# Quantised feed-forward behind a three-layer tower: where moments, maxima, scaling and stores are done

**Profiler page.** How to read it: one execution, slowest core, us unless ns; L and a number is a source line. 1 busy time by engine, 2 the same in 40 slices (tenths; PEclk the granted TensorE clock), 3 DMA queues, 4 the chain that set the end, 5 groups by cost and what they waited for, 6 DMA issues and landing times. The chain is left out here.

```text
span 1468.3 us, 42772 instructions
## 1 busy us (share of the span) xinstructions
PE 1143.9 (78%) x15133; PEld 977.4 (67%) x15133; DVE 897.1 (61%) x2279; ACT 843.8 (57%) x1867; POOL 757.3 (52%) x932
## 2 busy tenths in 40 slices
PE   3776788888879996888888879987899998633660
PEld 2655677777768885677777768876788887512250
DVE  3542567777734444677777344435677777467986
ACT  2432467877744343677777533434677787542862
POOL 3332356767656551666766545533667676721030
PEclk9887789999989998999999779998999999855875
DMA  7442111221100001122122000001121222100002
GB/s 230 158 139 70 55 56 54 72 63 54 56 2 0 0 0 55 57 64 67 58 65 68 6 1 0 0 27 53 54 59 54 63 64 61 32 27 1 0 1 82
DMA packets 121009, 74.35 MB, mean 51 GB/s; under 512 B 14523, under 2 KB 117693, under 8 KB 120932
## 3 DMA queue, kind: packets, MB, share of 16 engines
q1 hardware_dynamic: 120932, 73.33, 16.8%
HBM read 51.09 MB, written 21.88 MB: 50 GB/s over the span
## 5 line engine op out<-in xcount | busy, mean ns | idle before, releaser
L488 POOL TENSOR_TENSOR prob_parts<-probs,prob_parts 128x352 f16<-128x352 f32 x384 | 324.1, 851 | 190.9 <-ACT prob_parts L616 190.4
L613 ACT ACTIVATE probs<-prob_scores 128x352 f32<-128x352 f32 (+1 forms) x576 | 277.1, 481 | 212.9 <-PE prob_scores L1181 208.7
L839 DVE TENSOR_REDUCE row_max<-max_scores 128x2 f32<-128x352 f32 x384 | 199.7, 521 | 157.2 <-PE max_scores L1151 156.0
L1181 PE MATMUL prob_scores<-qT,kT 128*128 128x176 f16 (+2 forms) x1152 | 187.4, 245 | 44.3 <-DMA qT<-offset_row 39.1
L491 POOL TENSOR_TENSOR prob_parts<-probs,prob_parts 128x384 f16<-128x384 f32 x192 | 173.9, 913 | 91.5 <-ACT prob_parts L619 88.9
L1151 PE MATMUL max_scores<-kT,qT 128*128 128x176 f16 (+2 forms) x1152 | 190.1, 248 | 16.2 <-DMA kT<-qk_saved 14.3
L616 ACT ACTIVATE prob_parts<-prob_scores 128x352 f16<-128x352 f32 x384 | 181.8, 473 | 0.0
L1104 PE MATMUL work<-xT,qkv_w 96*128 96x256 f16 (+1 forms) x864 | 135.3, 300 | 4.4 <-DVE xT L803 4.4
L514 POOL TENSOR_TENSOR pixel_parts<-hid,pixel_parts 128x490 f16<-128x490 f32 x96 | 113.9, 1214 | 45.9 <-DVE pixel_parts L936 45.9
L1202 PE MATMUL turn<-v,prob_parts 128*128 128x17 f16 x3168 | 123.3, 171 | 6.0 <-POOL prob_parts L488 3.0
L1202 PEld LDWEIGHTS turn<-v,prob_parts 128*128 128x128 f16 x3168 | 118.1, 96 | 14.7 <-POOL prob_parts L488 7.3
(11 more groups left out here) (227 smaller groups left out, 2292.2 us busy)
## 6 DMA issues: line engine op xcount, KB each, us to landing
qk_saved<-stage_hi SPq DMA_DIRECT2D x48, 192.0 KB, 2.1
qk_saved<-stage_lo SPq DMA_DIRECT2D x48, 192.0 KB, 2.3
qT<-qk_saved SPq DMA_DIRECT2D x144, 64.0 KB, 2.4
kT<-qk_saved SPq DMA_DIRECT2D x144, 64.0 KB, 2.6
pixels<-in_pixels SPq DMA_DIRECT2D x8, 768.0 KB, 5.0
hid<-in_pixels SPq DMA_DIRECT2D x8, 768.0 KB, 6.1
qT<-qk_saved SPq DMA_DIRECT2D x144, 32.0 KB, 1.8
kT<-qk_saved SPq DMA_DIRECT2D x144, 32.0 KB, 1.8
```

Source lines behind the costliest of these rows:

```text
L488: pool.tensor_tensor(local_view(lo), probs[hd % PB][:, 0:2 * WIDE].rearrange("p (a c) -> p a c", a=2), local_view(hi), ALU.subtract).then_ ...
L613: act.activation(probs[hd % PB][:, 0:width], scores[:, 0:width], ACT.Exp, scale=1 / SS).then_inc(exp_done, 1)
L839: dve.tensor_reduce(row_max[b][:, :, hd], scores[:, 0:2 * WIDE].rearrange("p (t k) -> p t k", t=2), AX.X, ALU.max).then_inc(max_done, 1)
L1181: last = pe.matmul(dst[:, at:at + w], lhsT=kT[b][:, hd, t * P:(t + 1) * P], rhs=qT[b][:, hd, q:q + w], start=(l < DEPTH), stop=True, skip_ ...
```

**Timings so far.**

- median of 3 runs: 1467.48 us (1461.39 to 1468.34)
- profiled execution: time / span: 1470.12 / 1468.3 us
- mean granted TensorE clock: 0.893
- busy over the span: PE 78%, DVE 61%, ACT 57%, POOL 52%
- SyncE's DMA queue: 73.33 MB in 120932 packets

**Task.**

```python
def ffn(x, w1, b1, w2, b2):
    cs = 2.0 ** round_ln(abs(x).max(axis=(0, 1)) ** 0.5 / abs(w1).max(axis=0) ** 0.5)
    xq = fq_act_asym(x / cs)                 # 8 bits, minimum and maximum over everything
    h = einsum('bnc,hc->bnh', xq, fq_weight(w1 * cs)) + b1
    hq = fq_act_sym(gelu(h))                 # 8 bits, largest magnitude over everything
    out = einsum('bnh,ch->bnc', hq, fq_weight(w2)) + b2
    return fq_act_asym(out)                  # minimum and maximum over everything
```

**Modification.**

- The mean and variance of the final `h` are taken by DVE at the end of each step of the causal layer, one image per step, into `last_moments`. `feed_forward` then makes the reciprocal roots and shifts of all 16 images with one operation each.
- The weight scaling of `w2` moves from image 6 to image 0 of the first stage.
- GELU reads two PSUM banks and handles four images per operation (24 instead of 48); the largest magnitude is reduced behind every GELU (24 reductions instead of 8).
- In the third stage ACT copies the PSUM result to SBUF, POOL multiplies by the scales, and DVE adds the bias and takes the maximum in one operation; the padding columns of `hq` are written by a small DVE operation per image instead of once by POOL. One maximum and one minimum per image instead of two of each.
- Half of the stores are issued by ACT's queue, three images behind its scaling.

```diff
+            def moments_of_result(n, b):                      # causal layer, DVE
+                dve.wait_ge(h_ready, count(stage, 1, n, 1))
+                dve.sem_inc(dve_passed, 1)
+                for t in range(2):
+                    dve.bn_stats(final_stats[b][:, t, :], h[:, n, t * D:(t + 1) * D]).then_inc(last_stats, 1)
+                dve.wait_ge(last_stats, count(0, 2, n, 2))
+                dve.sem_inc(dve_passed, 1)
+                for t in range(2):
+                    dve.bn_aggr(final_moments[b][:, t, :], final_stats[b][:, t, :]).then_inc(last_ready, 1)
+                dve.wait_ge(last_ready, count(0, 2, n, 2))
+                dve.tensor_copy(last_moments[:, n, :, :], final_moments[b][:, :, :])
...
                 if has_next:
                     set_max(next_one, 1 - b, 1)
+                if has_done and l == DEPTH:
+                    moments_of_result(done, 1 - b)
...
-            sp.dma_start(outs[n, P:N, :], result[0:N1, n, D:2 * D]).then_inc(stored, 16)
...
     @block.gpsimd
     def _(pool):
-        pool.memset(minus_half[:, :], -0.5)
-        pool.memset(eps[:, :], EPS)
+        pool.memset(minus_half[:, :, :], -0.5)
+        pool.memset(eps[:, :, :], EPS).then_inc(f_root_set, 1)
+        pool.wait_ge(f_root_set, 1)
+        pool.tensor_tensor(var_eps[:, :, :], last_moments[:, :, :, 1], eps[:, :, :], ALU.add).then_inc(f_var, 1)
+        pool.wait_ge(f_var, 1)
+        pool.tensor_tensor(rstd[:, :, :], var_eps[:, :, :], minus_half[:, :, :], ALU.pow).then_inc(f_rstd, 1)
         pool.memset(half[:, :], 0.5)
         pool.memset(magic[:, :], TWO23)
         pool.memset(ends[:, :, :], 0.0)
-        for b in range(2):
-            pool.memset(hq[b][:, :, N:NP], 0.0)
-            pool.memset(xq[b][:, :, :, :], 0.0)
+        for x in xq:                                          # four buffers instead of two
+            pool.memset(x[:, :, :, :], 0.0)
         pool.memset(w1qT[:, :, :], 0.0).then_inc(f_set, 1)
         pool.wait_ge(f_set, 1)
-        for n in range(IMAGES):
-            reciprocal_root(n, n % 2)
...
         for n in range(IMAGES):
-            pool.wait_ge(out_mult, n + 1)
-            pool.tensor_tensor(result[:, n, :], result[:, n, :], b2_row[:, :, :].rearrange("p t d -> p (t d)"),
-                               ALU.add).then_inc(out_ready, 1)
+            pool.wait_ge(out_copied, n + 1)
+            if n == 0:
+                pool.wait_ge(out_scaled, 2)
+            pool.tensor_tensor(result[:, n, :], result[:, n, :], out_row[:, :, :].rearrange("p t d -> p (t d)"),
+                               ALU.mult).then_inc(out_mult, 1)
...
     @block.scalar                                             # starts with act.wait_ge(f_set, 1), as before
-        for m in range(PAIRS):
+        for m in range(FOURS):
             gelu(m)
...
-        for n in range(IMAGES):
-            view = g[:, n, :, :]
-            act.activation(view, view, ACT.Identity, bias=magic[:, 0:1],
-                           scale=scale_inv[:, 1:2]).then_inc(h_scaled, 1)
+        for n in range(IMAGES + 3):
+            if within(n):
+                view = g[:, n, :, :]
+                act.activation(view, view, ACT.Identity, bias=magic[:, 0:1],
+                               scale=scale_inv[:, 1:2]).then_inc(h_scaled, 1)
+            if within(n - 3):
+                act.wait_ge(out_mm, n - 3 + 1)
+                act.activation(result[:, n - 3, :], banks[(n - 3) % 2][:, 0:2 * D], ACT.Copy).then_inc(out_copied, 1)
...
-        for n in range(IMAGES):
-            act.activation(result[:, n, :], result[:, n, :], ACT.Identity, bias=magic[:, 0:1],
-                           scale=scale_inv[:, 2:3]).then_inc(o_scaled, 1)
+        for n in range(IMAGES + 3):
+            if within(n):
+                act.activation(result[:, n, :], result[:, n, :], ACT.Identity, bias=magic[:, 0:1],
+                               scale=scale_inv[:, 2:3]).then_inc(o_scaled, 1)
+            if within(n - 3):
+                act.wait_ge(o_final, n - 3 + 1)
+                act.dma_start(outs[n - 3, P:N, :], result[0:N1, n - 3, D:2 * D]).then_inc(stored, 16)
...
     @block.vector
+        dve.wait_ge(f_rstd, 1)
+        dve.scalar_tensor_tensor(shift[:, :, :], last_moments[:, :, :, 0], -1.0, rstd[:, :, :], ALU.mult,
+                                 ALU.mult).then_inc(f_shift, 1)
         for n in range(IMAGES):
-            if within(n + 2):
-                norm_stats(n + 2, n % 2)
-                norm_shift(n + 2, n % 2)
-            if n == 6:
+            if n == 0:
                 w2_scaling()
             if n == 9:
                 w2_integers()
             y_ends_of(n)
...
-        for m in range(PAIRS):
-            if m + 2 < PAIRS:
-                x_quantise(m + 2)
-            g_end(m)
+        for m in range(FOURS):
+            for c in range(HC):
+                if c in (0, 2) and m + 1 < FOURS:
+                    x_quantise(2 * m + 2 + c // 2)
+                g_end(m, c)
...
         def h_integers(n, b):
             dve.wait_ge(h_scaled, n + 1)
             need(dve, out_mm, n - 1)
-            dve.tensor_scalar(hq[b][:, :, 0:N], g[:, n, :, :], TWO23, 127.0, ALU.subtract, ALU.min).then_inc(h_ints, 1)
+            dve.tensor_scalar(hq[b][:, :, 0:N], g[:, n, :, :], TWO23, 127.0, ALU.subtract, ALU.min)
+            dve.tensor_scalar(hq[b][:, :, N:NP], g[:, n, :, 0:NP - N], TWO23, 127.0, ALU.subtract,
+                              ALU.min).then_inc(h_ints, 1)
 
         def output(n):
-            dve.wait_ge(out_mm, n + 1)
-            dve.tensor_tensor(result[:, n, :], banks[n % 2][:, 0:2 * D], out_row[:, :, :].rearrange("p t d -> p (t d)"),
-                              ALU.mult).then_inc(out_mult, 1)
+            dve.wait_ge(out_mult, n + 1)
+            dve.tensor_tensor_reduce(result[:, n, :], result[:, n, :], b2_row[:, :, :].rearrange("p t d -> p (t d)"), 1.0,
+                                     -3.0e38, ALU.add, ALU.max, o_max[:, n:n + 1]).then_inc(out_ready, 1)
 
         def output_ends(n):
             dve.wait_ge(out_ready, n + 1)
-            view = result[:, n, :].rearrange("p (t d) -> p t d", t=2)
-            dve.tensor_reduce(o_max[:, :, n], view, AX.X, ALU.max)
-            dve.tensor_reduce(o_min[:, :, n], view, AX.X, ALU.min).then_inc(out_ended, 1)
+            dve.tensor_reduce(o_min[:, n:n + 1], result[:, n, :], AX.X, ALU.min).then_inc(out_ended, 1)
...
         for n in range(IMAGES):
             if within(n + 2):
                 h_integers(n + 2, n % 2)
+            output_ends(n)
             if within(n + 1):
                 output(n + 1)
-            output_ends(n)
```

More of the change, by code:

```diff
@@ L121, in build @@
         ident32 = keep.enter_context(nc.sbuf_tensor("ident32", [P, P], F32))
+        last_moments = keep.enter_context(nc.sbuf_tensor("last_moments", [P, IMAGES, 2, 2], F32))
         with ExitStack() as ctx:
-            tower(nc, ctx, keep, a, h, ident32)
+            tower(nc, ctx, keep, a, h, ident32, last_moments)
         if not only_tower:
             with ExitStack() as ctx:
-                feed_forward(nc, ctx, keep, a, h, ident32, out)
+                feed_forward(nc, ctx, keep, a, h, ident32, last_moments, out)
 def need(eng, sem, value):
@@ L163, in run_phases, with tower @@
         phase["run"]()
-def tower(nc, ctx, keep, a, h, ident32):
+def tower(nc, ctx, keep, a, h, ident32, last_moments):
     def sb(name, shape, dt):
@@ L204, in tower @@
     var_eps = [sb(f"var_eps{i}", [P, 2], F32) for i in range(2)]
+    final_stats = [sb(f"final_stats{i}", [P, 2, 6], F32) for i in range(2)]
+    final_moments = [sb(f"final_moments{i}", [P, 2, 2], F32) for i in range(2)]
     rstd = [sb(f"rstd{i}", [P, 2], F32) for i in range(2)]
@@ L263, in tower @@
     var_ready = sem("var_ready")
+    last_stats = sem("last_stats")
+    last_ready = sem("last_ready")
     rstd_ready = sem("rstd_ready")
@@ L1359, in _, with feed_forward @@
         run_phases(attention, mlp, start)
-def feed_forward(nc, ctx, keep, a, h, ident32, out):
+def feed_forward(nc, ctx, keep, a, h, ident32, last_moments, out):
     def sb(name, shape, dt):
@@ L1374, in feed_forward @@
     PAIRS = IMAGES // 2
+    FOURS = IMAGES // 4
     yT = sb("yT", [P, IMAGES, 2 * N], F32)
@@ L1390, in feed_forward @@
     spread = sb("spread", [C, 2, P], F32)
[L1391 to L1397, removed]
+    var_eps = sb("f_var_eps", [P, IMAGES, 2], F32)
+    rstd = sb("f_rstd", [P, IMAGES, 2], F32)
+    shift = sb("f_shift", [P, IMAGES, 2], F32)
+    minus_half = sb("f_minus_half", [P, IMAGES, 2], F32)
+    eps = sb("f_eps", [P, IMAGES, 2], F32)
     half = sb("f_half", [C, 4], F32)
@@ L1401, in feed_forward @@
     y_min = sb("y_min", [C, 2, IMAGES], F32)
[L1402 to L1405, removed]
+    g_max = sb("g_max", [P, 1, HC * FOURS], F32)
+    o_max = sb("o_max", [P, IMAGES], F32)
+    o_min = sb("o_min", [P, IMAGES], F32)
     y_ends = sb("y_ends", [C, 2, 2], F32)
@@ L1427, in feed_forward @@
```

(86 more changed lines are left out.)

**Estimate beforehand.** The prediction took each feed-forward stage to be bound by something else and summed by stage: 1467.5 - 15.5 (first stage) + 4 (causal layer) - 0.5 (GELU) - 5 (stores) = 1450.5 us, range 1438 to 1462.

**After the run.** Change in run time: -2.7%.

| | before | after |
|---|---|---|
| median (runs) | 1467.91 us (4) | 1425.93 us (4; 1421.39 to 1436.10) |
| ratio, 95% interval | | 0.9729 (0.9679 to 0.9779) |
| profiled execution, span | 1468.3 us | 1419.6 us |
| mean granted TensorE clock | 0.893 | 0.911 |

The profiled execution of the changed kernel is the fastest of its four, so the 48.7 us between the two profiles overstate the gain by some 7.

The account below looks back on a forecast made before the run.

Parts of the forecast that it names:

- First stage: 15 to 16 us gained: Feed-forward's first stage: ACT sets the pace at 1.64 us per image once all moments are ready; last minimum near 1324.
- 0.2 us per image for the moments, most fits in DVE's idle time: Causal layer: DVE gets about 1.2 us more per image; 0.2 charged, plus 1.3 behind the last, together 4 us lost.
- GELU stage: 0.5 us gained: Feed-forward's GELU stage: DVE's reductions and quantising bind it and keep their size; 0.5 us gained.
- Third stage: no change: Feed-forward's third stage: DVE sheds an operation, full ACT gets the copy, path about 3 us; no change, within 3 us.
- slow case: Moments delay next heads' maxima 1.5 us per image, third-stage loop takes 3.3 instead of 2.3; about 1482 us; slower: 0.05.
- Two queues give back 5 us: Stores at the end: the queue's issuing binds, with DMA at a share of 0.38; two queues give back 5 us.

**Why the prediction was wrong.**

**The main cause of the result is one that the forecast did not have: where tiles start in SBUF.** The step of the forecast that failed is a term that it put at nothing: its sum starts from 1467.5 us and alters only the last layer's moments and the feed-forward, so every transfer and every layer ahead of them was taken to stay as it was. The change cut the time by 42 us, 1467.91 to 1425.93. The kernel before with nothing but an unused tile of 192 bytes in front of its query and key staging tiles took 1436.96 us instead of 1463.82, 26.9 us less; the changed kernel with an unused tile of 64 bytes there took 1453.58 instead of 1425.93, 27.7 more. The new tiles for moments (256 bytes, then 128, with padding 448 in all) happened to move the staging tiles, which queries and keys leave for DRAM from and come back to, from 64 bytes past a multiple of 256 to a multiple of 256. At that place the 64 KB transfers landed after 2.2 us instead of 2.4 to 2.6 and the row of offsets after 1.8 instead of 2.0. In each image of a local layer SyncE waits for the last store to land before it issues the loads, and issues the row behind them, for which TensorE waits: with the 192 bytes in front the first of the two took 2.14 us instead of 2.34 and the second 1.87 instead of 2.12. The period of a local layer fell from 15.60 to 15.18 us, that of the causal layer (without moments) from 16.47 to 16.01. The opening stretch gained too: up to the first softmax sum 177.6 us against 185.2.

What the change does on purpose is worth about 10 us: 1463.82 to 1453.58 in one set of runs with the tiles unaligned in both kernels, 1436.96 to 1425.93 with them aligned, across two sets. The forecast said 17. (27 and 10 are 37, not 42: the kernel before took 1463.82 us in 13 later runs, 4 less than in the four beside the changed kernel.) Without the tiles the change would have been faster too, by 10 us; nearly three quarters of the gain come from a cause that the forecast did not have. Step by step:

- *First stage: 15 to 16 us gained.* Right in kind: the stage fell from 59.6 to 39.4 us, 20.2 gained. ACT did set the pace, 1.34 us per image instead of the 1.64 summed from single durations, since operations in a row overlap (the two applications of 0.54 us each take 0.98 from start to end, and the copy starts before they are done). The root over 32 values took 5.44 us (5 estimated), and POOL's memsets behind it, for which ACT still waited, another 4.8.
- *0.2 us per image for the moments, most fits in DVE's idle time.* Mis-sized. With the tiles aligned the causal layer went from 16.01 to 16.54 us per image, 8.5 us in all against the 3.2 charged. DVE was idle a quarter of the time, but at other moments: the five operations hold it for 1.56 us at the end of a step (from 1150.06 to 1151.62 us in one image), and the next maximum follows without a gap. Part of it reaches TensorE, which in 120 us of the layer waits 2.6 us for DVE's subtraction on queries and keys, a wait that is not there without the moments; the rest is not traced. The forecast also summed 3.2 and 1.3 as 4. Profile against profile this cost does not show, 16.47 against 16.56 us, because the alignment gave back as much. The last image's moments cost 1.4 us, as charged (1.3).
- *GELU stage: 0.5 us gained.* 0.3 measured. DVE's reductions went from 8 of 3.20 us to 24 of 1.16 and still bind.
- *Third stage: no change.* Wrong: 7.0 us lost, where 3 were allowed. DVE shed work, but one image now takes 2.47 instead of 2.14 us. The forecast named the loop over PE, ACT, POOL and DVE (its slow case had 3.3 us per image) and then took it for hidden; it isn't, DVE waits 10.7 us for POOL. With the third stage put back as it was, the changed kernel returned to 2.13 us per image and took 1421.90 us. Two things lengthen the loop that the forecast left out. The small padding operation takes 0.99 instead of 0.19 us when POOL is running, in 4 of 16 images. And an image's matmuls, hidden behind a full DVE before, now stand on the path, with 1.16 us at the full clock of 2.4 GHz and 2.10 at the lower level of 1.2; the granted clock was 0.70 over this stage, and 0.81 with the stage put back. No run separates the two. The Trainium skill, page SBUF — State Buffer, section Who interferes with whom, says that a DVE operation of this kind in a two-port mode and a POOL operation exclude each other for a whole instruction; the trace agrees in that the operation ends with POOL's.
- *Two queues give back 5 us.* 8.1 measured between the profiles; with two queues as the only change the kernel took 1455.18 instead of 1463.96 us. The queue's issuing did bind. The forecast had read 10 us between DVE's end and the end of the span and took half of it; 2.4 us are left (DVE ends at 1417.2, the span at 1419.6), and ACT's issuing did not reach the path, which stays on DVE.

The feed-forward's terms sum to 20.2 - 1.4 + 0.3 - 7.0 + 8.1 = 20.2 us gained, forecast 19.7, so there the gains above the forecast and the third stage's loss happened to cancel; the causal layer took back 8.5 instead of 3.2. The miss of 25 us (1450.5 against 1425.93) is then, within the spread of the runs, the alignment's 27 us less the 5 that the moments cost above their charge. (For the tower 27 less 8.5 leaves 18.5, which is what three of four profiles show.) The forecast's slow case did not come: its two losses, 24 and 16 us, measured 8.5 and 7.0. Its sum is off as well: 1467.5 + 24 + 16 - 21 is 1486.5, and what was charged is not in the 21.

The Trainium skill, page DMA: Bandwidth & Descriptors, section How a descriptor splits into AXI transactions, says that the first transaction of a descriptor which doesn't start at a multiple of 256 bytes starts at the multiple below, and that the bytes in between are fetched without use and still cost beats of the bus. The measured landings go with it in direction. What the runs show is that the start addresses do it; that the transfers are split so is not shown. They compare 64 bytes past with 0 only, so they don't tell a boundary of 256 from one of 128 bytes. An unused tile also moves all tiles declared behind it, those of the engines too. These are an unlikely cause, since POOL's largest group took 851 ns per operation without the 192 bytes and 853 with them while the landings fell, but no run moves the staging tiles alone. Stores from them and rows into them both gained 0.2 us.

**What to carry to other kernels.**

Before a change is judged, compare a stretch that it cannot have touched: here the layers ahead of it ran 0.4 us per image faster, and the same cause, start and causal layer included, made more than half of the result. Where a kernel moves many short rows between SBUF and DRAM on its path (512 bytes here), look up at which bytes those tiles start, put them at a multiple of 256 bytes and repeat the run with an unused tile in front; it costs one line and here gave 27 us. Idle time of an in-order engine takes new work only if it falls where the work is put. A chain handed over four engines is priced by its round trip, not by the busiest of them, and here part of it ran at the lower of TensorE's two clocks. And one profiled execution is not the kernel: with the same tower four of them differed by up to 12 us.

**What the runs showed of the hardware that was not expected.**

- The start address of a tile in SBUF, 64 bytes past a multiple of 256 or at one, changed the landing of the 64 KB loads into it by 0.2 to 0.4 us at 2.4 to 2.6 us; loads of 32 KB landed after 1.8 us either way. It also showed in the throughput of the opening loads. Their rate in slices of 1.5 us from the start, in GB/s, in the kernel before:

```profile
GB/s 0 163 402 414 399 198 214 334 289 295 290 290 290 283 219 213 365 246 154 86 352 119 0 0 11 0 0 172 422 410 255 355 123 0 0 0 0 44 165 369
```

and in the kernel before, shifted by 192 bytes:

```profile
GB/s 0 141 428 410 419 182 240 336 330 343 349 347 301 268 196 344 268 160 147 369 37 0 0 11 0 0 212 419 416 260 360 70 0 0 0 0 91 172 360 183
```

  Between 12 and 18 us, when by the order of issue the loads into `kT` and `qT` run (rows of 512 bytes), the plateau is at 290 in one and at 330 to 349 in the other. The changed kernel, shifted by 64 bytes, is at 289 to 293 there.
- A power over 32 values per partition took 5.44 us on POOL and over two 0.69: about 0.16 us per value, (5.44 - 0.69) / 30. One large power is cheaper than 16 small ones (5.4 against 16 x 0.69 = 11 us), but all of it comes before the first use.
- A copy of four values per partition on DVE took 0.17 to 0.63 us in the causal layer (median 0.44), where POOL is busy 70% of the time; that POOL is the cause is not shown.
